# DLRM tower kernel: late slots laid out at row 64 and written by ScalarE, a new TensorE order with filler products

### What is the reference?

```python
e = jnp.stack([tbl_0[ids[:, 0]], ..., tbl_49[ids[:, 49]]], axis=1)   # 512 x 50 x 16
gram = jnp.einsum('bid,bjd->bij', e, e)
z = gram[:, _I_IDX, _J_IDX]                                          # 512 x 1225
h = jnp.concatenate([z, dense_ctx], axis=1)                          # 512 x 1241
h = jnp.maximum(h @ W_top1 + b_top1, 0.0)                            # 512 wide
h = jnp.maximum(h @ W_top2 + b_top2, 0.0)                            # 256 wide
y = h @ W_top3
```

### Which lines change?

The second group of late rows in a slot starts at row 64 instead of 48, and the moves are laid around it (nine instead of eight). ScalarE copies the late columns of tile 2 from PSUM straight into the slots of `z`, in 16 instructions in place of eight copies to `gram` and two DMAs. The last tile's copies out of the transposes are two instructions each. The third layer of tile 2 goes to another PSUM bank. TensorE's order is new, and in four places it makes products whose result nobody reads (`fill`).

```diff
--- before.py
+++ after.py
@@ -62,15 +62,16 @@
 
 SLOTS = 11
 LATE_SLOT = 5
-LATE_AT = FIELDS - 2
+LATE_AT = 64
 LATE_ROWS = LATE_AT + FIELDS - 1
-MOVES = [(97, 18, 5, 6, 0, 12), (0, 32, 0, 5, 0, 33), (37, 32, 0, 5, 0, 28), (69, 27, 0, 5, 0, 23),
-         (96, 22, 0, 5, 0, 18), (115, 11, 5, 6, 0, 6), (32, 5, 0, 5, 32, 33), (118, 5, 0, 5, 0, 1)]
+MOVES = [(49, 15, 5, 6, 0, 12), (0, 32, 0, 5, 0, 33), (37, 32, 0, 5, 0, 28), (69, 27, 0, 5, 0, 23),
+         (96, 22, 0, 5, 0, 18), (113, 11, 5, 6, 0, 6), (32, 5, 0, 5, 32, 33), (118, 5, 0, 5, 0, 1),
+         (124, 2, 5, 6, 15, 12)]
 DENSE_AT, DENSE_ROWS, DENSE_SLOTS = 123, 4, 4
 SLOT_ROWS = [127] * 4 + [123] + [126] * 6
 
 
-SP_MOVES = [3, 4, 4, 4]
+SP_MOVES = [4, 5, 5, 5]
 
 OH_RING = 6
 
@@ -147,7 +148,7 @@
         gram_ok = sem("gram_ok")
         gram_out_act, gram_out_dve = sem("gram_out_act"), sem("gram_out_dve")
         z_in = [sem(f"z_in{t}") for t in range(TILES)]
-        late_z_in = [sem(f"late_z_in{t}") for t in range(TILES - 1)]
+        late_z_in = [sem(f"late_z_in{t}") for t in range(TILES - 2)]
         prod_ok, dots_ok, flipped, late_z = sem("prod_ok"), sem("dots_ok"), sem("flipped"), sem("late_z")
         dense_z = [sem(f"dense_z{t}") for t in range(TILES)]
         layer1, h1_ok, layer2, h2_ok = sem("layer1"), sem("h1_ok"), sem("layer2"), sem("h2_ok")
@@ -158,7 +159,7 @@
 
 
         LATE_STEP = 2 * TILES
-        OUTS_ACT = [8, 8] + [4] * 6 + [8]
+        OUTS_ACT = [8, 8] + [4] * 6 + [16]
         OUTS_DVE = [0, 0] + [4] * 6 + [0]
 
         def act_outs(n):
@@ -182,6 +183,10 @@
 
         def h2_at(t, c):
             return ps_h1[:, 0, :] if t == LAST and c == 1 else ps_h2[:, c * P:(c + 1) * P]
+
+
+        def y_at(t):
+            return ps_gram[QUADS - 1][:, 0:1] if t == LAST - 1 else ps_h2[:, 2 * P:2 * P + 1]
 
         def table_rows(b):
             s0, s1 = BANKS[b]
@@ -212,12 +217,13 @@
             return gram[0:n, 0:n, at:at + RUN]
 
 
-        def filled_late(q, half):
-            return ps_gram[q][64 * half:64 * half + FIELDS, 0:HALF * LATE].rearrange("i (n j) -> i j n", n=HALF)
-
-        def samples_late(q, half):
+        def filled_late(q, half, k):
+            return ps_gram[q][64 * half:64 * half + FIELDS - 1, 0:HALF * LATE].rearrange(
+                "i (n j) -> i j n", n=HALF)[:, k:LATE:2, :]
+
+        def slots_late(q, half, k):
             at = QUAD * q + HALF * half
-            return gram[:, EARLY:FIELDS, at:at + HALF]
+            return z[LATE_AT * k:LATE_AT * k + FIELDS - 1, 0, LATE_SLOT:SLOTS, at:at + HALF]
 
         block = ctx.enter_context(nc.Block())
 
@@ -255,9 +261,8 @@
                     move(sp, z_in[t], t, *m)
 
             def late_move(t, k):
-                rows = LATE_AT + k
-                sp.dma_start(z[LATE_AT * k:LATE_AT * k + rows, t % 2, LATE_SLOT:SLOTS, :],
-                             gram[0:rows, EARLY + k:FIELDS:2, :]).then_inc(late_z_in[t], 16)
+                sp.dma_start(z[LATE_AT * k:LATE_AT * k + FIELDS - 1, t % 2, LATE_SLOT:SLOTS, :],
+                             gram[0:FIELDS - 1, EARLY + k:FIELDS:2, :]).then_inc(late_z_in[t], 16)
 
             for t in range(2):
                 dense_to_z(t)
@@ -268,8 +273,6 @@
                 sp.wait_ge(layer1, 4 * (t - 1))
                 dense_to_z(t)
                 moves(t)
-            copied(LATE_STEP)
-            late_move(2, 0)
             sp.wait_ge(y_ok, TILES)
             sp.dma_start(out.rearrange("(p t) o -> p (t o)", t=TILES), y[:, :]).then_inc(out_ok, 16)
             sp.wait_ge(out_ok, 16)
@@ -339,10 +342,13 @@
                         act.activation(samples(t, r, q, half), filled(t, q, half), ACT.Copy).then_inc(gram_out_act, 1)
 
             def late_out():
+                act.wait_ge(layer1, 4)
                 act.wait_ge(gram_ok, LATE_STEP + 1)
                 for q in range(QUADS):
                     for half in range(HALVES):
-                        act.activation(samples_late(q, half), filled_late(q, half), ACT.Copy).then_inc(gram_out_act, 1)
+                        for k in range(2):
+                            act.activation(slots_late(q, half, k), filled_late(q, half, k), ACT.Copy
+                                           ).then_inc(gram_out_act, 1)
 
             def copied(n):
                 act.wait_ge(gram_out_act, act_outs(n))
@@ -356,17 +362,14 @@
                 for m in MOVES[SP_MOVES[t]:]:
                     move(act, z_in[t], t, *m)
 
-            def late_move(t):
-                copied(LATE_STEP)
-                act.dma_start(z[LATE_AT:LATE_ROWS, t % 2, LATE_SLOT:SLOTS, :],
-                              gram[0:FIELDS - 1, EARLY + 1:FIELDS:2, :]).then_inc(late_z_in[t], 16)
-
             def last_to_z(s):
                 act.wait_ge(flipped, s + 1)
                 if s == 0:
                     act.wait_ge(layer1, 4 * (LAST - 1))
-                act.activation(z[0:LATE_ROWS, LAST % 2, LATE_SLOT + s, :], ps_gram[s % QUADS][0:LATE_ROWS, 0:P],
-                               ACT.Copy).then_inc(late_z, 1)
+                for at in (0, LATE_AT):
+                    done = act.activation(z[at:at + FIELDS - 1, LAST % 2, LATE_SLOT + s, :],
+                                          ps_gram[s % QUADS][at:at + FIELDS - 1, 0:P], ACT.Copy)
+                done.then_inc(late_z, 1)
 
             def relu1(t):
                 if t == 0:
@@ -386,7 +389,7 @@
 
             def copy_y(t):
                 act.wait_ge(layer3, t + 1)
-                act.activation(y[:, t:t + 1], ps_h2[:, 2 * P:2 * P + 1], ACT.Copy).then_inc(y_ok, 1)
+                act.activation(y[:, t:t + 1], y_at(t), ACT.Copy).then_inc(y_ok, 1)
 
             high_part(0)
             for g in range(len(BANKS)):
@@ -412,17 +415,14 @@
             moves(LAST)
             copy_y(1)
             late_out()
-            late_move(2)
-            last_to_z(0)
-            last_to_z(1)
-            last_to_z(2)
+            for s in range(4):
+                last_to_z(s)
             relu1(2)
-            last_to_z(3)
+            last_to_z(4)
             relu2(2)
-            last_to_z(4)
-            copy_y(2)
             last_to_z(5)
             relu1(LAST)
+            copy_y(2)
             relu2(LAST)
             copy_y(LAST)
 
@@ -601,6 +601,11 @@
         @block.tensor
         def _(pe):
 
+
+            def fill(n):
+                for _ in range(n):
+                    pe.matmul(ps_look[0][:, 0:P], lhsT=w1[:, 0, 0:P], rhs=w1[:, 0, 0:P], start=True, stop=True)
+
             def look(t, g):
                 n = len(GROUPS) * t + g
                 b0, b1 = GROUP_BANKS[g]
@@ -713,26 +718,36 @@
                 return pe.matmul(h2_at(t, c), lhsT=w2[:, k, c * P:(c + 1) * P], rhs=h1[:, k, :],
                                  start=k == 0, stop=k == HIDDEN1 // P - 1)
 
+
+            def second_half(t, c):
+                if c == 0:
+                    pe.wait_ge(w2_in, 16)
+                    if t >= 1:
+                        pe.wait_ge(y_ok, t)
+                    pe.wait_ge(h1_ok, 4 * (t + 1))
+                for k in range(HIDDEN1 // P):
+                    last = layer2_product(t, c, k)
+                if c == HIDDEN2 // P - 1:
+                    last.then_inc(layer2, 1)
+
             def second(t):
-                pe.wait_ge(w2_in, 16)
-                if t >= 1:
-                    pe.wait_ge(y_ok, t)
-                if t < LAST:
-                    pe.wait_ge(h1_ok, 4 * (t + 1))
+                for c in range(HIDDEN2 // P):
+                    second_half(t, c)
+
+            def last_second():
+                pe.wait_ge(h2_ok, 2 * LAST)
+                for k in range(HIDDEN1 // P):
+                    if k < 2:
+                        pe.wait_ge(h1_ok, 4 * LAST + k + 1)
+                    else:
+                        pe.wait_ge(h1_last, k - 1)
                     for c in range(HIDDEN2 // P):
-                        for k in range(HIDDEN1 // P):
-                            last = layer2_product(t, c, k)
-                else:
-                    for k in range(HIDDEN1 // P):
-                        if k < 2:
-                            pe.wait_ge(h1_ok, 4 * t + k + 1)
-                        else:
-                            pe.wait_ge(h1_last, k - 1)
-                        for c in range(HIDDEN2 // P):
-                            last = layer2_product(t, c, k)
+                        last = layer2_product(LAST, c, k)
                 last.then_inc(layer2, 1)
 
             def third(t):
+                if t == LAST - 1:
+                    pe.wait_ge(late_z, QUADS)
                 for c in range(HIDDEN2 // P):
                     if t < LAST:
                         pe.wait_ge(h2_ok, 2 * (t + 1))
@@ -740,7 +755,7 @@
                         pe.wait_ge(h2_ok, 2 * t + 1)
                     else:
                         pe.wait_ge(h2_last, 1)
-                    last = pe.matmul(ps_h2[:, 2 * P:2 * P + 1], lhsT=h2[:, c, :], rhs=vec[:, 6 + c:7 + c],
```

(47 more changed lines are left out.)

### What does the profiler show before the change?

How to read it: one execution, slowest core, us unless ns; L and a number is a source line. 1 busy time by engine, 2 the same in 40 slices (tenths; PEclk the granted TensorE clock), 3 DMA queues, 4 the chain that set the end, 5 groups by cost and what they waited for, 6 DMA issues and landing times.

```text
span 146.3 us, 4929 instructions
## 1 busy us (share of the span) xinstructions
PE 108.2 (74%) x2190; PEld 102.2 (70%) x2190; DVE 100.1 (68%) x194; ACT 39.2 (27%) x93; POOL 95.6 (65%) x103
## 2 busy tenths in 40 slices
PE   0000596577968984696999099999999879999982
PEld 0000595576857973696898099999889669999971
DVE  6399979999999989958637132070433499999510
ACT  0897000000093900000531303340741024103221
POOL 2777777778777877777777777777777778600000
PEclk9999999855797589559999857999999955999999
DMA  4959999910000045000002621014003301300000
GB/s 98 354 193 339 372 430 333 364 18 11 7 11 11 11 102 101 10 11 7 11 11 57 119 45 11 6 24 103 13 11 65 68 13 31 62 2 0 4 0 1
DMA packets 8577, 12.59 MB, mean 86 GB/s; under 512 B 2576, under 2 KB 6498, under 8 KB 8428
## 3 DMA queue, kind: packets, MB, share of 16 engines
q1 hardware_dynamic: 3943, 8.81, 18.2%
q10 hardware_dynamic: 1540, 2.67, 6.5%
q0 software_dynamic: 3072, 0.79, 4.9%
HBM read 9.73 MB, written 0.03 MB: 67 GB/s over the span
## 4 chain that ended last, share of the span: by engine, by line
PE 34%; POOL 23%; DVE 21%; issue 11%; ACT 6%; ACTq 2%; DMA 2%; DVEq 0%
POOL emb_b L288 23%; PE ps_look L676 8%; PE ps_look L621 7%; DVE onehot L462 6%; DVE pairs L473 6%; PE ps_h L621 4%; PE ps_h L676 4%; PE ps_gram L656 3%; DVE tbl L445 3%; PE ps_gram L645 3%; ACT gram L339 3%; PE ps_h L713 3%; DVE tbl L450 2%; ACTq L319 2%; PE ps_gram L621 2%
## 5 line engine op out<-in xcount | busy, mean ns | idle before, releaser
L288 POOL DMA_INDIRECT emb_b<-in_tbl,ids x96 | 95.0, 990 | 31.1 <-issue 28.6
L621 PE MATMUL ps_look<-tbl,onehot 128*128 128x96 bf16 x236 | 19.0, 248 | 22.0 <-DVE onehot L462 21.3
L339 ACT ACTIVATE gram<-ps_gram 50x400 f32<-50x400 f32 (+1 forms) x40 | 18.7, 467 | 55.3 <-PE ps_gram L645 54.5
L676 PE MATMUL ps_h<-z,w 126*128 126x128 f32 (+2 forms) x264 | 32.3, 282 | 0.0
L621 PEld LDWEIGHTS ps_look<-tbl,onehot 128*128 128x128 bf16 x236 | 16.0, 123 | 23.0 <-DVE tbl L450 16.3
L676 PEld LDWEIGHTS ps_h<-z,w 126*128 126x128 f32 (+2 forms) x264 | 31.3, 198 | 0.2
L526 DVE COPY gram<-ps_gram 38x304 f32<-38x304 f32 (+1 forms) x24 | 12.1, 504 | 21.2 <-PE ps_gram L645 20.6
L462 DVE TENSOR_SCALAR onehot<-id_all,iota_f 128x1280 bf16<-128x1280 f16 (+2 forms) x56 | 24.9, 504 | 0.6 <-PE ps_look L621 0.4
L645 PE MATMUL ps_gram<-emb_t 16*50 16x50 f32 (+1 forms) x1024 | 15.6, 227 | 7.4 <-issue 5.3
L645 PEld LDWEIGHTS ps_gram<-emb_t 16*50 16x50 f32 (+1 forms) x1024 | 13.3, 125 | 9.8 <-issue 6.3
L621 PE MATMUL ps_h<-tbl,onehot 128*128 128x96 bf16 x154 | 13.3, 259 | 3.1 <-DVE pairs L473 2.6
(11 more groups left out here) (43 smaller groups left out, 78.5 us busy)
## 6 DMA issues: line engine op xcount, KB each, us to landing
id_all<-id_scratch SPq DMA_DIRECT2D x4, 832.0 KB, 11.8
w<-in_w_slots SPq DMA_DIRECT2D x1, 2816.0 KB
emb_b<-in_tbl,ids POOLq DMA_INDIRECT x96, 2.5
tbl<-in_small_tbl ACTq DMA_DIRECT2D x2, 400.0 KB, 4.0
tbl<-in_small_tbl ACTq DMA_DIRECT2D x3, 256.0 KB, 5.2
z<-gram SPq DMA_DIRECT2D x8, 80.0 KB
w<-in_W_top SPq DMA_DIRECT2D x1, 512.0 KB, 14.2
z<-gram SPq DMA_DIRECT2D x3, 144.0 KB
```

The lines of the kernel that those rows point to most:

```text
L288: pool.indirect_dma_start(out=emb_b[:, t % 2, k, 0:DIM], out_offset=None, in_=a[f"tbl_{BIG[k]}"], in_offset=bass.IndirectOffsetOnAxis(ap=i ...
L339: act.activation(samples(t, r, q, half), filled(t, q, half), ACT.Copy).then_inc(gram_out_act, 1)
L621: last = pe.matmul(look_bank(t, b)[:, 2 * PARTS * k:2 * PARTS * (k + 1)], lhsT=onehot[:, c % OH_RING, s - GROUPS[g][0], :], rhs=tbl3[:, at ...
L676: return pe.matmul(h1_at(t, c), lhsT=w1[0:r, s, c * P:(c + 1) * P], rhs=z[0:r, t % 2, s, :], start=start, stop=stop)
```

### What were the times without the change?

| | before |
|---|---|
| median of 3 runs | 148.59 us (147.77 to 148.95) |
| profiled execution, its own time | 148.16 us |
| span of the profile | 146.3 us |
| TensorE (PE) busy | 108.2 us (74%) |
| VectorE (DVE) busy | 100.1 us (68%) |
| ScalarE (ACT) busy | 39.2 us (27%) |
| GpSimd (POOL) busy | 95.6 us (65%) |
| mean granted TensorE clock | 0.872 |

### Faster or slower?

The edit cost 2.4% of the run time.

The changed kernel took 151.87 us (median of 4 runs, 151.18 to 153.01) against 148.77 us before. Its ratio to the kernel before is 1.0239, with a 95% interval of 1.0145 to 1.0333. Compared a second time, on the chip of other experiments, it was 1.0136 (1.0064 to 1.0209). It is slower in both. Ratios compare fast runs only, since a few runs of either kernel fall into a slower state; the medians hold all runs.

The account below looks back on a forecast made before the run. GpSimd's gathers pace the kernel to about 113 us, then TensorE, later than VectorE, sets the end. A 1.8 us gain minus 0.25 us gave 147.1 us; possible earlier VectorE gathers were extra. Predicted 147.0 us, range 145.6 to 149.0.

Parts of the forecast that it names:

- Which stream sets the end: After about 113 us: TensorE ends later than VectorE's last-tile dot products, starting the sixth transpose 1.8 us after they are there.
- The clock term: Before the sixth transpose: removing idle time ahead of the late Gram products holds TensorE's clock, winning at most about 1.8 us.
- The fillers' price: At the late Gram products: fillers running into them cost time, named only in the slower case of 149.1 us.
- The gap ahead of the third tile: Before 84.32 us: tile 0's second layer moves into a 4.11 us gap, removing idle time before the low-clock stretch.
- The doubled copy: Behind the sixth transpose: a second copy per slot adds about 0.25 us.
- The opposite case: Late Gram products lower the clock anyway; double copies, a wait and fillers make it 149.1 us; slower by over 1%: 0.10.
- the clock gap: From 119.57 us: 30 TensorE records at 190 ns each against 121 ns later, 2.1 us lost to the lower clock.

### Why was the prediction wrong?

It forecast 147.0 us, a gain of 1 to 1.5%, in a range up to 149.0 us. The kernel became 2.4% slower (1.4% in a second comparison), 151.87 us.

**The main cause of the outcome.** TensorE sets the end from the late Gram products of tile 2 on. In the profile of the changed kernel it reached them 3.75 us later (117.62 us instead of 113.87 us), and nothing ran faster behind them: the way from there to the sixth transpose took 25.1 us, against 25.2 us. Three things lie in front of them.

- TensorE was done with the work ahead at 115.7 us instead of 113.4 us. At the second layer of tile 1 it was already 1.55 us later (105.72 us against 104.17 us), mostly since the first layer of that tile, partly at the lower clock, had taken 4.11 us instead of 2.62 us; a wait of 1.25 us with no releaser, just ahead of the third layer of tile 1, came on top, and some 0.5 us was won back.
- Their input came late too: its last transpose on VectorE ended at 115.72 us instead of 113.82 us, after a wait of 1.95 us with no releaser shown (by the program it waits for tile 2's last gathers). So a shorter stretch of TensorE would have won nothing in this profile.
- The 18 filler records then took 2.17 us, 1.9 us of it with the input already there.

2.3 and 2.17 us, less the 0.52 us that TensorE had waited for its input before, make the 3.75 us but for 0.2. In a second profile of the changed kernel the input was there at 113.76 us, and the fillers alone kept TensorE from it until 115.94 us.

The runs put the largest part of the loss, some 0.8 to 1.0%, on TensorE's new order and ScalarE's direct copies together, and a smaller and less sure part on the fillers. New rows, ninth move and doubled copies, in the old order and with tile 2's late columns still moved by DMA, cost 0.2% (a ratio of 1.0021, 0.9980 to 1.0061). The whole change without its fillers costs 1.05 to 1.25%, with them 1.4 and 2.4%. What lies between 0.2% and 1.05% belongs to the new order and the direct copies (the change without fillers, run beside the former, had 1.0065 to 1.0145, so the intervals are just separated). The new layout with direct copies in the old order took 1.03% (0.22 to 1.85) more than the kernel before, so a cost of the copies isn't excluded, and which of the two carries it stays open. For the fillers, with and without them the intervals overlap, and the nine late ones alone, put into the kernel before, cost 0.47% (0.02 to 0.92).

Without the fillers the loss lies amid the late Gram products. In both profiles of that kernel they began as early as before (113.69 and 113.74 us), but the first layer of the last tile followed 8.1 and 8.25 us later, against 5.70 us. The waits without a releaser amid them came to 1.9 and 3.0 us, against 0.9 us. And the records between ran more slowly while the nine moves of the last tile were in flight. The same window of the kernel before and of the changed kernel without fillers (length, busy us and records of PE, PEld, DVE, ACT, POOL, then granted clock, DMA share, GB/s):

```profile
115.00:117.00 2.00, 1.80 (x144) 1.51 (x134) 1.14 (x3) 0.00 (x0) 1.47 (x2) 1.00 0.16 24
```

```profile
115.00:117.00 2.00, 1.60 (x51) 1.20 (x42) 0.75 (x1) 0.17 (x1) 1.42 (x2) 1.00 0.45 104
```

The clock is the full one in both, and 51 records ran in place of 144. The new order puts ten first-layer records ahead of the last Gram round, whose results the moves carry. When the moves were held back, in the old order, until tile 2's last gather had landed, the late Gram products ran beside them and took 7.2 us with 1.0 us of waits without a releaser, and that kernel took 2.1% (1.58 to 2.59) more than the kernel before. So beside the waits, moves that run into the late Gram products are a second reason for the new order's cost; no run tells the two apart.

**Which stream sets the end: right.** TensorE was later than VectorE's dot products by 1.8 us and is now later by 5.8 us (sixth transpose at 142.72 us, dot products done at 136.9 us). So what TensorE lost went into the time. VectorE's dot products did end 0.4 us earlier, as the prediction had thought possible (it named 0.5 to 1 us), and that was worth nothing.

**The clock term: the step that failed.** The prediction had the fillers and the filled gap hold the clock through the late Gram products, worth 1.8 us. The clock was at its lower level for 6.9 us before (117 to 124 us) and 6.8 us after (some 3 us later), so nothing of the 1.8 us came. In the kernel before with only the nine late fillers it read 0.50 from 120 to 124 us. The engine was busy with full-width products until it turned to the late Gram products in both the changed kernel and that one, and it fell all the same; what stood between was a stretch of 12-column products. The wait amid them is not the reason either: in the kernel before the clock read 0.78 in 116 to 118 us, so it had fallen ahead of the wait at 118.42 us. Nor was the 0.52 us of idle time ahead of them, since the changed kernel has none. Longer idle time does tell: in the four profiles in which TensorE waited 0.9 to 2.8 us ahead of them, the low level lasted some 10 us. The Trainium skill says in "TensorE: Matmul & The Clock Gate", section "What's actually happening", that a clock gate which reacts to the array's activity sets the rate. The traces agree as far as they go: in this stretch the clock was at its full level when the late Gram products began, and it fell amid them or in the wait between them, at 116 to 122 us, in all eleven profiles.

**The fillers' price: left out of the sum.** It was named only for the opposite case. The gap to be filled was 0.52 us, and the nine products take 2.17 us. The mistake was to give TensorE slack there that it would have only if it had come out of the stretch ahead 1.65 us earlier. It came out 2.3 us later. A part of such a delay came back: alone in the kernel before the nine products cost 0.7 us, and the late Gram products behind them took 5.20 us up to the next layer, against 5.70 us without them.

**The gap ahead of the third tile: filled, and given back.** The second layer of tile 0 went into the gap of 4.11 us, and its 16 records took 2.02 us at the full clock instead of 3.72 us. But ScalarE sat in its DMA issues until 83.7 us and could only then make the layer's input, and the next stage waited for its moves. Timeline of the changed kernel:

```profile
71.08 5.06 PE L681 MATMUL ps_h<-z,w 127*128 127x128 f32 x22
...
85.09 2.02 PE L718 MATMUL ps_h<-h,w 128*128 128x128 f32 x16 [1.11 <-ACT h L381]
...
90.22 4.11 PE L681 MATMUL ps_h<-z,w 127*128 127x128 f32 x22 [0.54 <-DMA z<-gram]
```

The first layer of tile 1 began at 90.22 us, against 89.85 us before, and ran partly at the lower clock, 4.11 us instead of 2.62 us. The moves came late because 22 records of tile 0 had taken 5.06 us at the lower clock (0.50 in 72 to 76 us), where the kernel before had the full clock and took 2.72 us.

**The doubled copy: right in size, and one wait missed.** The prediction put 0.25 us behind the sixth transpose; it was 0.28 us. With the first two transposes back to back TensorE also waited 0.53 us for ScalarE's copy of the first; that is inside the stretch that came out even. The third layer of tile 2 did run inside the wait for the copy of the sixth, as forecast.

**The opposite case: right in kind, too small.** It had the clock gap stay, the fillers run into the late Gram products and the double copies cost a little, and ended at 149.1 us. It took them on top of an otherwise unchanged path; the waits without a releaser, 2.4 us more than before, had no place in it.

### What carries over to other kernels?

A filler product is work on the engine that sets the end: count its time as a cost wherever the input behind it is ready before it ends (here 2.17 us of fillers cost 0.7 us in the kernel before), and credit the clock only from a run in which the lower level went away. A mean granted clock that rises (0.872 to 0.909) says nothing before it is known in which stretch it rose. When work is put ahead of a transfer, ask what the transfer will then run beside. When an order of short products is changed, look for waits with no releaser and count records up to them: if they stay at one record number, they move with everything that is put ahead of them.

### What was not expected of the hardware?

TensorE stops for 0.8 to 2.0 us at a fixed place in its instruction stream amid short products, in ten of the eleven profiles. In the changed kernel without fillers two such stops lie exactly 128 records apart (behind record 119 and record 247 of the late Gram products, 0.74 and 1.74 us), and each record stands for a product with its weight load, so 256 instructions. The Trainium skill, "Runtime: NRT & Kernel Launch", section "Instruction fetch mechanics", has each engine refilled in blocks of 16 KiB or 256 instructions by a DMA queue of its own, mostly hidden. The spacing agrees; hidden they are not here, where 128 records of 12-column products take 2.3 us (the 128 from 117.70 us).

The traces show such transfers, on a queue that the profile calls "instruction". The DMA view of the changed kernel from 119.5 to 122.5 us, in 40 slices, and its row of that queue (packets, MB, share of 16 engines):

```profile
DMA  0000000700000000022230000000000000000002
...
q8 instruction: 1, 0.02, 1.9%
```

The 7 is one packet of 16 KB that starts at 120.1 us, and 1.9% of 16 engines over 3 us are 0.9 us. It ended at 121.0 us, amid the stop, and TensorE went on at 122.45 us, 1.45 us later. In all ten profiles with the stop TensorE went on 1.25 to 1.51 us after the last such packet had ended, and 2.2 to 2.9 us after it had started, which is about as long as 128 of these records take, or longer. In the eleventh, with the moves held back, the packet ended at 119.4 us, while the slower records ahead of that place were still running, and there was no stop. That the stops are waits for these refills rests on this match of time and place: no run took the refills away, and why the new order's stops are longer was not tried.
